# Moving the turns and tables of the last K group one chunk earlier in a fused convolution and adapter kernel

## The diff under test

In both orders the numbers are the chunks behind which a part of group g is put. K_TURNS places the turns and decay arguments on VectorE, and with them the sines on ScalarE; ScalarE's exponentials stand behind the chunk after that. K_TABLES places the products of sines and exponentials on VectorE, and K_AT, which stays, the matmuls on TensorE and the store of K.

```diff
-K_AT, K_TABLES, K_TURNS = (None, None, 0, 3), (None, None, None, 2), (None, None, None, 1)
+K_AT, K_TABLES, K_TURNS = (None, None, 0, 3), (None, None, None, 1), (None, None, None, 0)
```

## The program it belongs to

```python
# x: (128, 64, 1024); four residual layers, one after the other
dt = exp(log_dt); A = -exp(log_A_real) + 1j * A_imag; dtA = A * dt[:, None]
P = dtA[:, :, None] * arange(length)
Cs = Cc * (exp(dtA) - 1.0) / A
K = 2.0 * einsum('hn,hnl->hl', Cs, exp(P)).real            # 64 channels x 1024 lags
x = x + mask * (causal_conv(x * mask, K) + x * mask * D)   # by FFT in the reference
x = x + lora(x, A1[id1], B1[id1])                          # rank 16
x = x + lora(x, A2[id2], B2[id2])                          # rank 16
x = x + (einsum('bct,bcd->bdt', x, weights[id3]) + biases[id3].T)
```

## The kernel as it stood

| what | us |
|---|---|
| median of three runs | 199.70 (199.46 to 200.94) |
| the profiled execution | 200.81 |
| its span, on the slowest core (core 4) | 199.0 |
| spans of the other cores | 191.3 to 198.8 |
| PE, DVE, ACT, POOL busy on core 4 | 124.9, 143.1, 83.9, 22.8 |
| chain that ended last, by engine | DVE 40%, PE 39%, issue 12%, ACT 5% |

### Profiler output for the unedited kernel

One profiled execution on the slowest core, in us unless ns is written; L12 is line 12 of the kernel. 1 busy time (PEld: TensorE's weight loads), 2 busy tenths in 40 slices (PEclk: granted clock), 3 DMA queues, 4 the chain that ended last, 5 costly groups with the idle time before them and its releaser, 6 DMA issues.

```text
span 199.0 us, 6652 instructions; the slowest of 8 cores (191.3 to 199.0 us)
## 1 busy us (share of the span) xinstructions
PE 124.9 (63%) x2928; PEld 100.9 (51%) x2928; DVE 143.1 (72%) x305; ACT 83.9 (42%) x120; POOL 22.8 (11%) x27
## 2 busy tenths in 40 slices
PE   0000101731859816949884598399998499999981
PEld 0000101721748705947774597388988376555630
DVE  3899997999518988267797679648787645776761
ACT  2237073084113771671762081821564323534431
POOL 1377720100100000121011004000000000000000
PEclk9999999996666985996999699859999958999999
DMA  4999566988999991698799788752600000342234
GB/s 99 261 302 288 154 211 163 215 213 228 223 239 258 239 245 31 156 207 206 211 214 228 176 161 194 142 140 86 144 3 7 2 3 0 128 189 111 105 130 189
DMA packets 13886, 32.35 MB, mean 163 GB/s; under 512 B 6242, under 2 KB 6562, under 8 KB 13858
## 3 DMA queue, kind: packets, MB, share of 16 engines
q1 hardware_dynamic: 9874, 25.65, 50.9%
q0 software_dynamic: 1840, 6.03, 10.5%
q10 hardware_dynamic: 2144, 0.25, 0.9%
HBM read 27.44 MB, written 4.49 MB: 160 GB/s over the span
## 4 chain that ended last, share of the span: by engine, by line
DVE 40%; PE 39%; issue 12%; ACT 5%; DMA 1%; DVEq 0%; ACTq 0%
PE ps L820 15%; PE ps L897 5%; DVE ps L662 3%; DVE y L659 3%; PE ps L959 3%; DVE x L666 3%; PE ps L910 3%; PE ps L953 2%; DVE xhl L652 2%; PE ps L834 2%; PE ps L969 2%; PE ps L927 2%; DVE work L531 2%; PE ps L854 1%; DVE bt L671 1%
## 5 line engine op out<-in xcount | busy, mean ns | idle before, releaser
L820 PE MATMUL ps<-xhl,toep 64*128 64x64 f16 (+11 forms) x2048 | 64.0, 222 | 11.8 <-issue 9.9
L820 PEld LDWEIGHTS ps<-xhl,toep 64*128 64x128 f16 x2048 | 59.2, 102 | 17.8 <-issue 15.5
L791 PE MATMUL ps<-k_v,k_u 128*32 128x32 f32 x128 | 2.6, 243 | 44.7 <-DVE k_v L614 44.7
L791 PEld LDWEIGHTS ps<-k_v,k_u 128*32 128x32 f32 x128 | 2.1, 153 | 45.3 <-DVE k_v L614 22.8
L429 ACT ACTIVATE x<-ps 128x512 f16<-128x512 f32 x16 | 9.6, 597 | 34.9 <-DVE ps L662 34.9
L425 ACT ACTIVATE y<-ps 128x512 f32<-128x512 f32 x16 | 9.4, 590 | 19.7 <-PE ps L820 19.6
L659 DVE TENSOR_TENSOR y<-ps,y 128x512 f32<-128x512 f32 x16 | 11.0, 685 | 9.3 <-ACT y L425 9.2
L834 PE MATMUL ps<-xhl,reverse 128*64 128x256 f16 x128 | 11.2, 295 | 10.2 <-DVE x L666 7.8
L683 DVE SCALAR_TENSOR_TENSOR a_hl<-work,a_hl 64x1024 f16<-64x1024 f32 x8 | 9.8, 1219 | 6.4 <-ACT a_hl L418 5.9
L666 DVE TENSOR_TENSOR x<-ps,x 128x512 f16<-128x512 f32 x16 | 11.0, 685 | 4.7 <-ACT x L429 4.6
L662 DVE COPY_PREDICATED ps<-mask,y 128x512 f32<-128x512 uint8 x16 | 11.2, 701 | 2.7 <-PE ps L834 1.2
(11 more groups left out here) (122 smaller groups left out, 220.5 us busy)
## 6 DMA issues: line engine op xcount, KB each, us to landing
toep<-k_rows SPq DMA_DIRECT2D x64, 272.0 KB, 6.5
out<-toep SPq DMA_DIRECT2D x8, 512.0 KB, 2.8
x_back<-in_x_back SPq DMA_DIRECT2D x5, 512.0 KB, 8.9
x_back<-in_x_back POOLq DMA_DIRECT2D x3, 512.0 KB, 8.7
mix<-in_consts SPq DMA_DIRECT2D x1, 512.0 KB, 16.4
const<-in_consts SPq DMA_DIRECT2D x1, 192.0 KB, 5.2
par_in<-in_par SPq DMA_DIRECT2D x1, 160.0 KB, 2.2
k_rows<-khl ACTq DMA_DIRECT2D x8, 20.0 KB, 6.4
```

The lines of the kernel that those rows point to most:

```text
L820: last = PE.matmul(to, m.toep[rows, q % TS, cols, part], xs, start=(d == 0 and part == 0), stop=(d == LAGS - 1 and part == 0))
```

## Forecast, written ahead of the run

VectorE was taken to bound chunks 2 to 4; chunk 4 was to start 5.2 us earlier, some of it lost to transfer waits, leaving 199.7 - 4.2 = 195.5 us, range 193.0 to 198.6.

## Timing with the edit

New time over old: 0.9887, so faster.

| | kernel before | changed kernel |
|---|---|---|
| median of 20 runs each, us | 199.77 | 197.25 |
| ratio, 95% interval | | 0.9887 (0.9855 to 0.9919) |
| profiled execution: span of the slowest core | 199.0 (core 4) | 195.3 (core 2) |
| the other cores | 191.3 to 198.8 | 191.8 to 194.4 |

The kernel became 1.1% faster (0.8 to 1.5%), 2.3 to 2.5 us, inside the predicted range and at a bit more than half of the forecast gain of 4.2 us.

The account below looks back on a forecast made before the run.

Parts of the forecast that it names:

- That VectorE bounds the stretch before the change: Around chunks 2 to 4 VectorE is the bound, not TensorE, which waits 4.43 us for tables and 2.26 us before.
- When chunk 4 starts: With turns, arguments and tables moved one chunk earlier, chunk 4 starts at about 72.3 us instead of 77.46, 5.2 us sooner.
- That the delay of chunk 1 hurts nobody: Chunk 1 is kept 2.5 us later, behind ScalarE's stores and sines, harmlessly, since chunk 3 starts only at 65.28 us.
- Behind chunk 4 both orders hold the same work: After chunk 4 the work is unchanged; some gain goes to transfer waits, and the slowest core ends about 4 us sooner.
- The way to the other side: Chunk 1's delay meets DMA-bound stretch, stops inside chunks grow on at least one core: 200.5 us; over 1% slower: 0.05.

## Review

### Why the prediction was right, and where its size was off

**That VectorE bounds the stretch before the change: right.** TensorE had stood 4.43 us for the tables of the last K group and 2.26 us for chunk 2's last step on the slowest core; with turns and tables one chunk earlier both waits are 0. Chunk 4 starts 5.9 us earlier in the mean of eight cores (73.0 instead of 78.9 us).

**When chunk 4 starts: right in the number, in part by luck.** On core 4 it starts at 72.47, and 72.3 had been worked out from the lengths of VectorE's and ScalarE's instructions. But VectorE was done with chunk 2's last step at 69.72, where 70.7 had been forecast, and TensorE did not wait for it: it came to the turn of x only at 71.25, held up by stops of 2.77 and 1.50 us inside chunks 2 and 3. (They had been 0.48 and 0.41 us in the kernel before; there TensorE had also come later to the first of them, as 90 matmuls took 4.67 us instead of 3.20.) On seven of the eight cores TensorE had no wait for VectorE left there, so its own stops set the start. For core 1 a gain of about 3.6 us had been named; the wait read there was 2.77 us, and no row gives the rest.

**That the delay of chunk 1 hurts nobody: right in the mean of the cores.** It is kept at 60.19 instead of 58.59 us on core 4, 1.6 us later where 2.5 had been forecast (the stores ahead of the sines took 2.92 us to issue, not 3.82). TensorE's idle time inside the convolutions ahead of chunk 4 is 5.5 us in the mean, 5.7 before. Single cores differ: on core 4 it grew from 3.7 to 7.1 us, on core 1 it fell from 8.8 to 4.5. With one execution of each kernel it is open whether the change had a part in either.

**"Behind chunk 4 both orders hold the same work", and so most of the gain reaches the end: too large.** The forecast took 4.2 us off, 1.0 less than the 5.2 us by which chunk 4 was to start earlier; the ratio 0.9887 of 199.8 us is 2.3. More was lost than that, and it was lost inside chunk 4 and not behind it. The main cause of the outcome is two waits that overlap. The order of the work held TensorE up for the tables; program code that comes late holds it up nearly as long at the same place, and while the first wait lasted, the second cost nothing. With the first gone TensorE runs 24 matmuls into chunk 4 and stops for 3.8 us in the mean (2.07 to 5.63 on the eight cores, 0 before). Of the 5.9 us, 1.9 are left at the end of chunk 4. Four measurements show that it is code: the stops moved by exactly 20 matmuls when 20 matmuls were put at the program's beginning; a packet of about 16 KB on the code queue arrives ahead of TensorE's restart (at about 75.5 us, restart at 78.33), after more than 6 us at a share of 98.4% for the load queue without one; in all 103 stops of over 0.5 us inside chunks 1 to 4 of the six kernels profiled TensorE went on 1.2 to 1.7 us after the end of the last code packet; and with the Toeplitz loads cut to an eighth, the stop inside chunk 4 is gone on every core and the same change is worth 5.9 us by the ratios (0.9794 against 0.9502; medians 197.47 and 190.75 us) instead of 2.3. About 1.3 us of what that cut gave inside chunk 4 are not the stop but the granted clock, which was 1.00 (2.4 GHz) there on core 4, and 0.50 (1.2 GHz) on the same core behind the stop in the changed kernel.

The page "Runtime: NRT & Kernel Launch" of the Trainium skill, section "Instruction fetch mechanics", says that an engine's program is refilled in blocks of 16 KiB, 256 instructions, by a DMA queue that the sequencer drives while it executes the current block. This agrees with the trace: 23 packets with 0.38 MB, and stops 127 or 128 pairs of weight load and matmul apart. It also calls the cost of crossing such a border mostly hidden. Here the crossing inside chunk 4 was hidden on every core with the loads cut, and behind the waits for VectorE in the kernel before; in the changed kernel, with the load queue at a share of 98.4% ahead of it on core 4, it cost 2.07 to 5.63 us, and the measurement decides.

**A part came back that the forecast didn't have.** From the end of chunk 4 to the end of chunk 5 the lead grew from 1.9 to 3.6 us. Before, TensorE had waited 1.8 to 3.5 us on the eight cores for the low half of chunk 4's result, which stood behind ScalarE's stores of K and its splits of adapter rows; in the changed kernel these ran while TensorE stood for its code, and that wait is 0.1 to 1.6 us. On core 4, TensorE's timeline before and after:

```profile
89.80 0.63 PE L834 MATMUL ps<-xhl,reverse 128*64 128x256 f16 x8 [2.84 <-DVE x L666]
88.53 0.63 PE L834 MATMUL ps<-xhl,reverse 128*64 128x256 f16 x8 [0.40 <-DVE x L666]
```

By the end of the chunks the lead is 2.8 us; part of what is lost on the way goes to a longer stop in chunk 6 (1.3 us in the mean before, 2.3 after). 2.8 us is within the spread of single executions of the 2.3 to 2.5 us measured for the whole. With the Toeplitz loads cut it goes the other way: the lead falls from 7.8 us at the end of chunk 4 to 5.8 at the end of chunk 5, as TensorE waits 4.3 us in the mean for chunk 4's last step on VectorE. Once code is on time, that wait is the next limit.

**The half that did it.** With the turns alone moved and the tables left behind chunk 2 the ratio was 0.9902 (0.9857 to 0.9947), the same within the measurement as 0.9887 for both. Chunk 4 then starts 3.2 us later and ends 0.6 us later in the mean of the cores, as the stop inside it came on three cores only. Whether the tables' half is worth some tenths of a microsecond stays open.

**The way to the other side** that was named, stops inside chunks that grow when transfers bunch up, is the one that acted, but it took back about two thirds of the gain inside chunk 4, not all of it, and it did so on every core and not on one. It had been tied to chunk 1's late keep; the stops ahead of chunk 4 came out the same in the mean, though (5.5 and 5.7 us), and the one that took the gain stands where TensorE had become early.

### What to carry to other kernels

When a wait on the path is removed, look at what was being fetched while it lasted: code blocks and loads that landed unseen behind it become the next wait, and only the difference is gained. Here TensorE's stops at no semaphore and no border of tiles, 254 to 256 instructions apart (127 or 128 pairs) and mostly gone once the loads were cut, were late code; adding a known number of instructions at the front and seeing them move by that number is a cheap proof. The gain of a reordering inside such a stretch is what late code leaves of the wait removed: 1.9 of 5.9 us at the end of chunk 4 here. With lighter loads the same edit was worth 5.9 us instead of 2.3.

### What the runs showed of the hardware that was not expected

- A code packet of 16 KB takes its place among data transfers. After a stop had ended at 70.19 us on core 4, the next packet came at about 75.5 us with the load queue at a share of 98.4%; with the loads cut they came every 4.25 to 4.5 us on the same core from 60 to 78 us, the pace at which TensorE used them, and from chunk 3 on the stops were gone.
- TensorE restarted 2.7 to 2.9 us after the start of the quarter of a microsecond in which the packet shows (75.25 and 77.93, 68.50 and 71.44, 63.00 and 65.89 us on the slowest core). The packet itself takes about 1.2 us of that, and 1.2 to 1.7 us lie between its end and the restart, also where one took 3.05 us. What happens in that time no view here shows.
- The clock can be lower behind a stop: on core 4 of the changed kernel the granted clock was 1.00 in the 24 matmuls ahead of the stop of 4.81 us inside chunk 4 (72.5 to 73.5 us) and 0.50 in the 104 behind it. On core 3, which stopped for 2.62 us, it was 1.00 all through chunk 4.
- Cutting most of the Toeplitz traffic gave the kernel before about 2%, and the changed one 3.9% by the ratios (0.9502 over 0.9887): in these kernels the same traffic cost more once the engines' own waits were out of the way.
